# A graph layer with mixture of experts on one core: the early key products in another order, and the experts' last step with one fetch, one product with a matrix of equal rows, and one store

### What does this kernel compute?

```python
xn = layernorm(x)
x = x + gnn(xn, edges) + mix(xn)      # two graph attention layers; linear attention
x = x + ffn(layernorm(x))

def mix(x):                            # 12 heads
    q, k, v = split(x @ w_qkv)
    q, k = elu(q) + 1, elu(k) + 1
    kv, k_sum = k.T @ v, k.sum(rows)
    return (q @ kv) / (q @ k_sum) @ w_proj + b_proj

def ffn(x):                            # 8 experts, 2 for each row
    gates, idx = top_k(softmax(x @ router_w), 2)
    gates = gates / gates.sum(-1)
    routed = sum over e of gate_e * ((silu(x @ w_gate[e]) * (x @ w_up[e])) @ w_down[e])
    shared = silu(x @ ws_gate) * (x @ ws_up) @ ws_down
    alpha = sigmoid(x @ sg_w + sg_b)
    return alpha * shared + (1 - alpha) * routed
```

### What does the change do?

At the start, the key product of the third tile's second half comes before the turns of the fifth and sixth tile, and the two small products that count edges by bucket come one key product earlier each. VectorE takes the third and fourth batch of row statistics earlier, and the multiplication that spreads the edge totals (`edge_bases`) later. The clearing of the counts and the self loops share a semaphore.

At the end, the 23rd tile has one fetch of 128 rows of `out`, for all its slots. A matrix `same` of 128 x 128 has the gate of slot k at (k, m) where slots k and m name the same row, and zero elsewhere; it is made by a turn of the row numbers, spread over the columns, and a comparison. ScalarE and VectorE copy the expert's product out of its banks, TensorE multiplies it with `same`, so that every slot holds the sum for its row, VectorE adds the fetched rows, and one store writes 128 rows, slots of the same row with equal values. Row numbers and gates of the tile come by a small transfer of their own (`info_last`).

```diff
--- before.py
+++ after.py
@@ -359,6 +359,10 @@
         change_i = route(3 * NB1, I32).rearrange("p (v r) -> p v r", v=3)
         loads_i = route(NTM, I32)
+        info_last = route(2)
+        rows_f = route(1)
+        same = hh[:, 1, 0:P]
+
         block = ctx.enter_context(nc.Block())
         tp, dv, sc, pl = nc.tensor, nc.vector, nc.scalar, nc.gpsimd
         rowsplit = [(0, T // 5 * 5 - 5), (T - 5, 5)]
...
@@ -634,6 +638,7 @@
             sp.wait_ge(s_info, 16 * 2 * NT)
             sp.wait_ge(s_padout, 16)
             sp.dma_start(slot_info[0:HP], info_dram.rearrange("(j h p) c -> p j h c", h=2, p=HP)).then_inc(s_infoin, 16)
+            sp.dma_start(info_last, info_dram[(NTM - 1) * P:NTM * P]).then_inc(s_infoin, 16)
             sp.wait_ge(s_et, 2)
@@ -649,7 +654,7 @@
             for i in range(3):
                 sp.wait_ge(s_ew[i], 16 * (NB1 + 2))
             sp.wait_ge(s_fout, 32 * NT)
-            sp.wait_ge(s_accout, 16 * 2 * NTM)
+            sp.wait_ge(s_accout, 16 * (2 * NTM - 1))
         def ffn_pool(pool):
             pl.iota(token_info[0:T, :, :, 1].bitcast(I32), pattern=[[0, 2], [1, NT]], base=0, channel_multiplier=NT)\
@@ -676,8 +681,8 @@
             pl.memset(accb, 0.0).then_inc(s_accz, 1)
             pool.wait_ge(s_accz, 1)
             pool.wait_ge(s_fout, 32 * NT)
-            pool.wait_ge(s_infoin, 16)
-            for j in range(NTM):
+            pool.wait_ge(s_infoin, 32)
+            for j in range(NTM - 1):
                 for h in range(2):
                     ids = bass.IndirectOffsetOnAxis(ap=slot_info[0:HP, j, h, 1:2].bitcast(I32), axis=0)
                     if 2 * j + h:
@@ -688,7 +693,13 @@
                     pool.wait_ge(s_accin, 16 * (2 * j + h + 1))
                     pl.indirect_dma_start(out[:, :], ids, accb[0:HP, h], None, bounds_check=N - 1, oob_is_err=False)\
                         .then_inc(s_accout, 16)
-            pool.wait_ge(s_accout, 16 * 2 * NTM)
+            ids = bass.IndirectOffsetOnAxis(ap=info_last[:, 1:2].bitcast(I32), axis=0)
+            pool.wait_ge(s_accout, 16 * 2 * (NTM - 1))
+            pl.indirect_dma_start(accb[:, 0], None, out[:, :], ids, bounds_check=N - 1, oob_is_err=False).then_inc(s_accin, 16)
+            pool.wait_ge(s_yd, 4 * (NTM - 1) + 2)
+            pool.wait_ge(s_accin, 16 * (2 * NTM - 1))
+            pl.indirect_dma_start(out[:, :], ids, accb[:, 0], None, bounds_check=N - 1, oob_is_err=False).then_inc(s_accout, 16)
+            pool.wait_ge(s_accout, 16 * (2 * NTM - 1))
         def ffn_pe(pe, xf_turn):
             pe.wait_ge(s_ws, 64)
@@ -806,6 +817,9 @@
                 h_transposes(j, b, 0)
                 if not (isinstance(j, int) and j == NTM - 1):
                     x_transposes(j + 1, 1 - b)
+                else:
+                    pe.wait_ge(s_last, 1)
+                    tp.transpose(ps[6][:, 0:P], rows_f.to_broadcast([P, P]), ident).then_inc(s_slot_xT, 1)
                 h_transposes(j, b, 1)
                 pe.wait_ge(s_ew[2], loads)
                 if not (isinstance(j, int) and j == 0):
@@ -822,6 +836,9 @@
             pe.wait_ge(s_et, 2)
             x_transposes(0, 0)
             over_tiles(pe, tile)
+            pe.wait_ge(s_last, 4)
+            for o in range(2):
+                tp.matmul(ps[7 - o][:, 0:384], same, gs[:, 1, o * 384:(o + 1) * 384], start=True, stop=True).then_inc(s_last, 1)
         def ffn_act(act):
             def take_xf(t):
@@ -871,6 +888,10 @@
                 sc.activation(hT[:, b, 0:3].rearrange("p k n -> p (k n)"), ps[0][:, 0:384], ACT.Copy).then_inc(s_hTa, 1)
                 if not last:
                     take_x(j + 1, 1 - b)
+                else:
+                    act.wait_ge(s_h, 2 * j)
+                    act.wait_ge(s_y, j + 2)
+                    sc.activation(gs[:, 1, 0:384], ps[4][:, 0:384], ACT.Copy).then_inc(s_last, 1)
             act.wait_ge(s_rows, 16 * 2 * NT)
             load_x(0, 0)
@@ -1135,13 +1156,31 @@
                     stt(out=cols, in0=ps[4 + o][HP * h:HP * h + HP, 0:384], scalar=slot_info[0:HP, j, h, 0:1], in1=cols,
                         op0=ALU.mult, op1=ALU.add).then_inc(s_yd, 1)
-            for j in range(NTM):
+            def last_rows():
+
+                dve.wait_ge(s_slot_xT, 2 * NTM + 1)
+                dv.tensor_scalar(same, ps[6][:, 0:P], rows_f[:, 0:1], info_last[:, 0:1], ALU.is_equal, ALU.mult).then_inc(s_last, 1)
+                dve.wait_ge(s_h, 2 * NTM - 2)
+                dve.wait_ge(s_y, NTM + 1)
+                dv.tensor_copy(gs[:, 1, 384:768], ps[5][:, 0:384]).then_inc(s_last, 1)
+                dve.wait_ge(s_accin, 16 * (2 * NTM - 1))
+                for o in range(2):
+                    dve.wait_ge(s_last, 5 + o)
+                    cols = accb[:, 0, o * 384:(o + 1) * 384]
+                    dv.tensor_tensor(cols, cols, ps[7 - o][:, 0:384], ALU.add).then_inc(s_yd, 1)
+
+            for j in range(NTM - 1):
                 take_h(j)
                 take_hT(j)
                 if j == 0:
-                    dve.wait_ge(s_infoin, 16)
+                    dve.wait_ge(s_infoin, 32)
+                    dv.tensor_copy(rows_f, info_last[:, 1:2].bitcast(I32)).then_inc(s_last, 1)
+                    dve.wait_ge(s_last, 1)
                 add_rows(j, 0)
                 add_rows(j, 1)
+            take_h(NTM - 1)
+            take_hT(NTM - 1)
+            last_rows()
@@ -1383,15 +1422,13 @@
             edge_totals()
             turn_x(2)
             turn_x(3)
+            edge_counts()
             key_product(2, 0)
-            edge_counts()
+            edge_starts()
             key_product(0, 1)
-            edge_starts()
             key_product(1, 1)
-            turn_x(4)
-            turn_x(5)
             key_product(2, 1)
-            for t in range(6, NT):
+            for t in range(4, NT):
                 turn_x(t)
             edge_work(1)
             pe.wait_ge(s_xta, XA)
@@ -1740,10 +1777,8 @@
             key_exp(0, 1)
             ln_std(2)
             key_exp(1, 1)
-            take_x(4)
-            take_x(5)
             key_exp(2, 1)
-            for t in range(6, NT):
+            for t in range(4, NT):
                 take_x(t)
             act.wait_ge(s_stats, 4)
             sc.activation(std2[0:T], var2[0:T], ACT.Sqrt, bias=epst[0:T]).then_inc(s_std, 1)
...
@@ -2090,19 +2125,19 @@
             bucket_onehots(4)
             normalise_rows(1)
             key_feature(0, 0)
+            group_stats(2)
+            key_feature(1, 0)
             dve.wait_ge(s_tot, 1)
             dv.tensor_copy(tot0, ps[4][:, 0:NBK]).then_inc(s_totc, 1)
             dv.tensor_copy(tot1[0:EC1], ps[5][0:EC1, 0:NBK]).then_inc(s_totc, 1)
+            group_stats(3)
+            bucket_chunks()
             edge_bases()
-            key_feature(1, 0)
-            group_stats(2)
             key_feature(2, 0)
-            bucket_chunks()
-            group_stats(3)
-            key_feature(0, 1)
             group_stats(4)
             ln_mean_var(2)
             bucket_starts()
+            key_feature(0, 1)
             normalise_rows(2)
             key_feature(1, 1)
             step(dv.tensor_tensor(var2[0:T], mv[0:T, :, 1], rstd[0:T], ALU.mult))
@@ -2132,8 +2167,8 @@
             dve.wait_ge(s_tabin, 3)
             dve.wait_ge(s_cz, 1)
             for t in range(NT):
-                dv.tensor_copy(counts[0:T, t, t * T:(t + 1) * T], ident[0:T, 0:T]).then_inc(s_diagc, 1)
-            dve.wait_ge(s_diagc, NT)
+                dv.tensor_copy(counts[0:T, t, t * T:(t + 1) * T], ident[0:T, 0:T]).then_inc(s_cz, 1)
+            dve.wait_ge(s_cz, NT + 1)
             counted = [0]
```

More of the change, by code:

```diff
@@ L404, in gps_layer @@
         s_tabin = sem("table_read")
-        s_cz = sem("counts_cleared")
-        s_diagc = sem("self_loops")
+        s_cz = sem("counts_cleared_and_self_loops")
         s_kps = sem("k_psum")
@@ L559, in gps_layer @@
         s_yd = sem("y_added")
+        s_last = sem("last_step")
         s_fout = sem("out_rows_written")
@@ L1847, in _ @@
             act.wait_ge(s_acc, NCH)
-            act.wait_ge(s_diagc, NT)
+            act.wait_ge(s_cz, NT + 1)
             act.wait_ge(s_qps, KD * NG)
```

### Where does the old version spend its time?

How to read it: one execution, slowest core, us unless ns; L and a number is a source line. 1 busy time by engine, 2 the same in 40 slices (tenths; PEclk the granted TensorE clock), 3 DMA queues, 4 the chain that set the end, 5 groups by cost and what they waited for, 6 DMA issues and landing times.

```text
span 1647.9 us, 21941 instructions
## 1 busy us (share of the span) xinstructions
PE 1554.3 (94%) x8496; PEld 1032.7 (63%) x8497; DVE 811.4 (49%) x1538; ACT 335.1 (20%) x492; POOL 252.5 (15%) x236
## 2 busy tenths in 40 slices
PE   6999999999899999999979999999999999999994
PEld 4466666557779999999977555444444444444441
DVE  6546447998876899984887333111111111111111
ACT  2321112001123245560372210100000100000000
POOL 1077830000000000000000027111111111111111
PEclk9999999999999999999989999999999999999997
DMA  9900020000004535223111327925628211614315
GB/s 251 353 1 2 2 61 1 1 1 1 1 1 111 159 84 170 57 42 71 44 46 59 144 48 162 341 75 176 221 79 290 95 48 48 215 43 159 96 31 186
DMA packets 85225, 163.79 MB, mean 99 GB/s; under 512 B 18762, under 2 KB 48704, under 8 KB 84889
## 3 DMA queue, kind: packets, MB, share of 16 engines
q1 hardware_dynamic: 66759, 119.07, 22.4%
q0 software_dynamic: 12128, 23.27, 6.2%
q10 hardware_dynamic: 6258, 20.40, 4.4%
HBM read 127.75 MB, written 37.56 MB: 100 GB/s over the span
## 4 chain that ended last, share of the span: by engine, by line
PE 69%; DVE 10%; POOL 7%; DMA 6%; issue 5%; ACT 1%; DVEq 1%; ACTq 0%; SPq 0%; POOLq 0%
PE bank L792 30%; POOL slot_table L1273 7%; PE bank L1592 6%; PE bank L1630 5%; PE bank L1494 5%; PE bank L1551 3%; PE bank L702 2%; PE bank L712 2%; PE bank L730 2%; DVE arena L2353 2%; PE bank L1430 2%; PE bank L1375 2%; DVE arena L2322 2%; PE bank L1678 1%; DMA out_dram<-arena 1%
## 5 line engine op out<-in xcount | busy, mean ns | idle before, releaser
L792 PE MATMUL bank<-arena 128*64 128x384 f32 x3312 | 541.5, 488 | 0.6 <-ACT arena L860 0.6
L792 PEld LDWEIGHTS bank<-arena 128*64 128x64 f32 x3312 | 237.6, 137 | 292.8 <-issue 291.9
L1135 DVE SCALAR_TENSOR_TENSOR arena<-bank,arena 64x384 f32<-64x384 f32 x92 | 52.6, 610 | 377.7 <-DMA arena<-out_dram,arena 223.0
L1630 PE MATMUL bank<-arena 125*125 125x198 f32 (+1 forms) x1200 | 191.7, 320 | 15.5 <-DVE arena L2322 15.4
L1630 PEld LDWEIGHTS bank<-arena 125*125 125x125 f32 x1200 | 184.9, 194 | 20.1 <-DVE arena L2322 19.8
L1592 PE MATMUL bank<-arena 128*125 128x192 f32 x960 | 162.2, 326 | 3.4 <-DVE arena L2275 2.5
L1592 PEld LDWEIGHTS bank<-arena 128*125 128x125 f32 x960 | 156.0, 188 | 4.3 <-DVE arena L2275 2.8
L1273 POOL DMA_INDIRECT slot_table<-arena x80 | 110.3, 1379 | 109.1 <-issue 109.1
L2159 DVE TENSOR_TENSOR arena<-arena,bank 125x417 f32 x186 | 109.3, 588 | 27.4 <-PE bank L1430 18.9
L2353 DVE SCALAR_TENSOR_TENSOR arena<-arena 125x1250 f32<-125x1250 f32 x60 | 90.8, 1514 | 10.2 <-ACT arena L1869 10.2
L659 POOL MEMSET arena<- 1x2500 f32 x1 | 2.2, 2176 | 598.1 <-DVE arena L2305 598.1
(11 more groups left out here) (296 smaller groups left out, 1566.4 us busy)
## 6 DMA issues: line engine op xcount, KB each, us to landing
arena<-in_L_ffn_w_gate_dram SPq DMA_DIRECT2D x9, 2304.0 KB, 9.2
arena<-in_L_ffn_w_up_dram SPq DMA_DIRECT2D x9, 2304.0 KB
arena<-in_L_ffn_w_down_dram SPq DMA_DIRECT2D x9, 2304.0 KB
arena<-score_rows ACTq DMA_DIRECT2D x18, 585.9 KB
expert_in<-arena SPq DMA_DIRECT2D x23, 384.0 KB, 10.1
arena<-expert_in ACTq DMA_DIRECT2D x23, 384.0 KB, 3.7
arena<-in_L_mix_w_qkv_dram SPq DMA_DIRECT2D x2, 2304.0 KB, 18.0
xn_columns<-arena SPq DMA_DIRECT2D x1, 3750.0 KB, 14.1
```

The source lines that it names most:

```text
L792: ins = tp.matmul(ps[bank][HP * h:HP * h + HP, 0:384], frm[:, b, k, HP * h:HP * h + HP], ew[h][i][:, k, n * 384:(n + 1) * 384], start=(k = ...
L1630: ins = tp.matmul(ps[bank][0:T, c * width:(c + 1) * width], ptile[0:T, j % NPT, dt * T:(dt + 1) * T], values(n - first, st), start=(st == ...
```

### What were the times without the change?

| what | value |
|---|---|
| median of 3 runs | 1648.29 us (1644.95 to 1649.01) |
| the profiled execution | 1649.6 us, span 1647.9 us, granted clock 0.982 |
| TensorE busy | 1554.3 us (94% of the span) |
| VectorE, ScalarE, GpSimd busy | 811.4, 335.1, 252.5 us |
| chain that ended last, by engine | PE 69%, DVE 10%, POOL 7%, DMA 6%, issue 5% |
| scatters of slots, L1273 | 80, mean 1379 ns |
| key products, L1375 | 240 matmuls, mean 506 ns |
| addition of an expert's half, L1135 | 92, mean 610 ns (64 x 384) |
| VectorE, product with two operands of 128 x 384, L1122 | mean 558 ns |
| ScalarE, copy of 128 x 384 out of a bank, L869 | mean 491 ns |

### What did the forecast say?

It took the chain that ended last as the bound: TensorE, ranks and GpSimd's scatters early, serial stores and fetch at the end. 1648.3 - 2.5 - 8.1 = 1637.7, stated as 1638.3 us for possible early loss; range 1634.0 to 1643.0.

### Did it help?

Run time stayed within half a per cent, down by 0.45%.

| | median | runs | range |
|---|---|---|---|
| before | 1651.07 us | 12 | 1644.95 to 1658.94 |
| after | 1644.16 us | 12 | 1640.15 to 1648.03 |

The ratio after to before is 0.9955, 95% interval 0.9942 to 0.9968: 7.4 us less (5.3 to 9.6). That is faster, and above the forecast 1638.3 us and its range (1634.0 to 1643.0). The profiled execution after took 1642.05 us, with a span of 1640.0 us against 1647.9.

A forecast was written before the change was run, and what follows sets the result against it.

The forecast's parts named there:

- the term for the end: Last two steps: store, fetch and store in series go, new work and a larger store come; net 8.1 us less.
- the term for the start: TensorE before the edge ranks: 13.7 us in the old order, 11.1 in the new, so 2.5 us less.
- the steps removed at the end: Last two steps: store, fetch and store in series, 10.7 us from first store's issue to second's, go.
- the 10.7 us between the two stores: End of kernel: from first store's issue at 1625.62 to second's at 1636.30, claimed to go entirely.
- the 1.2 us: The only store at the end: allowance for issue and landing of 128 rows where it had 64.
- TensorE's gap: After the sixth key product TensorE waited 1.10 us for normalised rows; in the new order the product follows at once.
- a microsecond won before the ranks should be worth about one at the end: Early chain: TensorE sets the ranks' start, ranks the 80 slot scatters, so gains pass through about one for one.
- the strongest way to slower: Rows of x land near 37 us, ranks 7 us later, 128-row transfers leave the end 3: 1652 us; slower 0.03.
- the new work behind the last product: Before the only store: copies, two products of 384 columns, two additions; about 1.4 us more.
- the one fetch is hidden: Last step: the fetch stays hidden, adding no time to the end.

### Why was the prediction too low?

It forecast 10 us less than the 1648.3 us of three runs; 7.4 us less were measured (5.3 to 9.6). The measured 1644.2 us lie 5.9 us above the forecast of 1638.3. Of these, 2.8 are the starting point, since twelve runs of the kernel before have a median of 1651.1 us; the other 3.1 are near the 2.7 by which the term for the end was too big, but the term for the start is not confirmed either, so the account does not close to the microsecond. The direction and the steps removed at the end were right.

**The end: 8.1 us forecast, 5.4 in the traces.** The new last step is the main cause of the gain. With it alone the kernel took 0.9975 of the time before (0.996 to 0.999), 4.1 us less; in its trace the time from the last expert product to the end of the span fell from 24.3 to 19.0 us. The prediction let the 10.7 us between the two stores go, and allowed 1.2 us for the issue and landing of a store of 128 rows where there had been 64. The 10.7 us did go. The step that failed is the 1.2 us: behind the store's issue the new kernel needed 15.16 us to the end instead of 11.60, 3.56 more. What the prediction had not seen is a load of 2304 KB of down weights that SyncE issues when the last expert product has ended, for a change of expert behind the last tile, and that nothing reads. The change removed the path but not the load, which now outlasts the store: the last wait of SyncE is 9.0 us for these weights, and none for the store is left. With the load taken out of the new kernel it needed 12.39 us behind the store's issue, 0.83 more than the kernel before without the load (11.56), so the bigger store alone is not the reason.

The 10.7 us, too, were read from a row with the load in it. Three of the first store's 5.81 us came from sharing the transfers with the load: with it taken out of the kernel before, the store landed in 2.80 us and the path between the two stores was 7.60 us.

So the sum is 10.68 removed - 1.70 added before the store (1.4 forecast) - 3.56 behind it (1.2 forecast) = 5.42 us. Without the load in either kernel it is 7.60 - 1.70 - 0.83 = 5.07 us. The load takes little from the gain, since it costs the kernel before (3.1 us) about as much as the kernel after (2.8); what it made wrong is the forecast's sum, which took the path before with the load in it and the end after without.

"128 rows where it had 64" was not so in the transfers either. With the load out of the way the one store moved some 117,000 bytes, 38 rows (39 GB/s over 3.00 us), the first store before as much, and the second half's fetch and store nothing: the last tile's second half is padding. The fetch and the second store that the change did away with moved no row, and the 0.83 us separate a last store of 128 slots with 38 rows from one of 64 slots with none. Leaving out the empty half instead, without the new matrix, was not tried.

The Trainium skill, page "DMA: Bandwidth & Descriptors", section "Issuing engines are not separate DMA queues", says that transfers of SyncE, ScalarE and GpSimd run on the same 16 engines and interleave. By that rule the trace agrees: GpSimd's store took 5.81 us beside SyncE's load and 2.80 without it. The same page of the Trainium skill, section "Anatomy of one DMA — SWDGE (gpsimd) path", gives a transfer of GpSimd about 2.0 us and its bytes at 436 GB/s. By it a store of 117,000 bytes would take an estimated 2.27 us and a transfer without bytes 2.0; the runs show 2.80 for the store, which decides, and 1.97 to 2.04 for the fetch that moved nothing.

**The start: 2.5 us forecast, 1.6 to 3.3 in the traces' stretch, and 0.3 at the end.** The forecast's own terms, 13.7 us for the old order and 11.1 for the new, give 2.6. That TensorE's gap closes was right: from the fourth key product to the first edge rank the new order took 18.68 us in three traces out of three. The old order took 20.28 to 21.97 there, since the granted clock fell in the stretch in two executions (0.81 over 47 to 56 us) and not in a third (1.00), so 1.6 to 3.3 us are won. The step "a microsecond won before the ranks should be worth about one at the end" is not confirmed. With the early order alone the kernel took 0.9998 of the time before (0.9985 to 1.0011): at most 2.5 us less, and not told from nothing. With the last early key product repeated, so that 15.3 us were put in ahead of the ranks, the end came 10.1 us later (6.4 to 13.5), some two thirds; but in the one trace of that kernel the last expert product ended 15.75 us later, all of it. The long stretch from the graph attention's first products to the last expert product took 1344.1 to 1349.3 us in seven traces, though nearly the same instructions run there, so single traces cannot tell. Whether a third is lost is open.

**The parts and the whole.** 4.1 and 0.3 us for the parts alone make 4.4, the whole made 7.4. The intervals are 2 to 2.5 us wide to either side, so the parts are compatible with the whole, and nothing more can be read from the difference. In the two profiles the span fell by 7.9 us: 1.3 us were there before any moved instruction, 3.4 came in the stretch of the early order (with the clock's part in it), 5.4 from the end, and 2.2 of the early lead were gone again when the last expert product ended. That this sum comes near the 7.4 us is luck: it rests on one execution of each kernel.

**What was right:** the new work behind the last product costs about what was forecast (1.70 us against 1.4), the one fetch is hidden, and the strongest way to slower did not happen: VectorE began the third batch of row statistics at 24.90, after 2.09 us of waiting for its rows of x, and not near 37.

### What carries over to other kernels?

Before a transfer's time to landing goes into a sum, look at what else the DMA engines carry in its window (397 GB/s and a share of 1.01 over 5.90 us, some 2,340,000 bytes beside a store of 117,000, tell that it isn't the store), and put in the time of an undisturbed one. Look also at what every engine waits for at the very end, SyncE's waits as well as the chain: work that nothing reads can outlast the path that is shortened. And look at how many rows a transfer by row numbers moves, and not only at how many it names: here 38 of 128. A gain far from the end is read from several executions, with the granted clock beside it, before it is counted one for one.

### What did the runs show of the hardware that was not expected?

The same instructions in the same order ran at different granted clocks from one execution to the next. Behind the same gaps of 1.10 and 0.85 us on TensorE the window from 47 to 56 us had 0.81 in the kernel before, and 0.81 in two other kernels with the old early order, but 1.00 in the kernel before without the load of down weights, which differs only 1.5 ms later; twelve matmuls took 5.25 us in the kernel before and 4.04 us in that one. Of the clock's two levels, 1.2 and 2.4 GHz, this window at 1.00 ran on the upper one throughout. The new order, in which three key products follow each other without a gap, took 18.68 us from the fourth key product to the first edge rank in each of three traces.

A fetch by row numbers in which no number named a row still took 1.97 to 2.04 us from issue to landing, at 0 GB/s.
